# Rewriting the opening steps of a routed mixture-of-experts kernel, with the weight scale applied last

## The chip, the cores and the metric

The kernel runs on one core of one Trainium2 chip. The metric is the device time of one execution in microseconds (us); lower is better. The core has TensorE (PE), VectorE (DVE), ScalarE (ACT), GpSimd (POOL) and SyncE (SP, a queue for transfers), each with its own in-order queue; they wait for each other by semaphores.

## The reference, cut to what matters

```
x = x + layernorm(attn(layernorm(x), W1, b1, w2, b2, Wc, bc))      # x: 16 batches, 512 tokens, 128
x = x + layernorm(ffn(layernorm(x), keys, w1, b1, w2, b2, rw, rb)) # 16 experts, 4 chosen, F = 512

def attn(x):                       def ffn(x):
    h = tanh(x @ W1.T + b1)            logits = -dist2(x, keys) + x @ rw.T + rb
    s = h @ w2.T + b2                  topv, topi = top_k(logits, 4)
    e = exp(s - max(s))                w = softmax(topv)
    ctx = cumsum(e*x) / cumsum(e)      hidden = gelu(x @ w1[e].T + b1[e])
    return tanh([ctx, x] @ Wc.T + bc)  return sum over chosen e of w * (hidden @ w2[e].T + b2[e])
```

## The kernel before, in words

There are three stages.

**Routing stage.** One round per batch of 512 tokens (4 blocks of 128, `BT`). Every engine has a function `step(s)` that calls its own part of several batches: attention of batch s and routing of batches some steps earlier. On TensorE a step is `hidden(s)`, `b2_rows(s-3)`, `scores_row(s)`, `project(s)`, `turn_w`, `turn_xn(s-2)`, `scores_col(s)`, `route_logits(s-2)`, `turn_x(s+1)`, `cumulate(s)`, `turn_w`, `turn_wsel(s-2)`, `ranks(s-2)` (L978 to L996). VectorE (L1379 to L1402) makes the statistics, `combine` (weighted sums by their denominators plus the projection), the routing (`choose`, `weights`, `places`) and `norms`, which takes the reciprocal square root of three groups of layer norms by three Newton steps of three instructions, each waiting for the one before. ScalarE (L745 to L777) makes the tanh, exp and the normed values (`norm1`, `norm3`).

The weights of the experts are split in the same rounds into a high and a low half-precision part: TensorE turns one 128x512 piece into the one buffer `psN` (`turn_w`), ScalarE writes the high part (`split_w`, L737), VectorE the low part (`split_w`, L1297), and only then may TensorE turn the next piece (`wlo_ready`). 32 pieces pass, two per round, one in the middle of the step and one late. The scale of the split is a power of two from the largest square of the weights: `square` on ScalarE (eight groups of two experts), `bounds_of_weights`, an all-reduce over partitions on GpSimd (L552), `scales_of_weights` on VectorE.

GpSimd scatters each batch's rows into per-expert regions of DRAM, 16 indirect transfers per batch, in the order of batches. Row buffers are four; batch b waits for the rows of batch b-4 to have landed.

**Expert stage.** 144 tiles of 256 rows. SP loads a tile, TensorE turns it and multiplies it with the first and second weights of its expert in three half-precision products, ScalarE applies gelu and the routing weight, VectorE splits the hidden values, GpSimd returns the rows by two indirect transfers per tile. VectorE's `choice(n)` waits for the return of tile n-4. The scatters of batches 14 and 15 are mixed into the first 96 returns, one scatter to three tiles (L578 to L583).

**Tail.** For each batch TensorE sums the four picked rows, VectorE adds them to `R` (L1507) and makes the last layer norm in groups of batches (`NORM_GROUPS`, `norm_steps`), ScalarE applies it, GpSimd adds it to `X` (L592), SP stores it.

In the opening, ScalarE's queue loads W1, Wc and the small vectors; TensorE waits for all eight transfers (`attn_in`, L845) and turns the attention weights.

Of the kernel before, what the change touches and what calls it, by code (L numbers as in the profile page):

```python
# [53 lines left out]

def full_tiles(b):
    return (T * K * (b + 1) - E * (SLOTS - 1) + SLOTS - 1) // SLOTS


LN_BOUND_SQ = 130.0

# [42 lines left out]
def norm_steps(v, c, stats, rstd, nmr, scr, last, shift=None):  # L103
# [4 lines left out]
    v.tensor_tensor(total, me, mo, ALU.add).then_inc(c.sem, c.step())  # L108
    v.tensor_tensor(diff, me, mo, ALU.subtract).then_inc(c.sem, c.step())
    v.tensor_tensor(q, m2e, m2o, ALU.add).then_inc(c.sem, c.step())  # L110
    v.wait_ge(c.sem, c.now())
    v.tensor_scalar(q, q, 1.0 / D, EPS, ALU.mult, ALU.add).then_inc(c.sem, c.step())
    v.tensor_tensor(diff, diff, diff, ALU.mult).then_inc(c.sem, c.step())
    v.wait_ge(c.sem, c.now())
    v.scalar_tensor_tensor(var, diff, 0.25, q, ALU.mult, ALU.add).then_inc(c.sem, c.step())
    v.wait_ge(c.sem, c.now())
    v.tensor_scalar(y.bitcast(I32), var.bitcast(I32), -0.5, float(0x5F3759DF), ALU.mult, ALU.add).then_inc(c.sem, c.step())
    for n in range(3):
        v.wait_ge(c.sem, c.now())
        v.tensor_tensor(a, y, y, ALU.mult).then_inc(c.sem, c.step())  # L120
        v.wait_ge(c.sem, c.now())
        v.scalar_tensor_tensor(a, a, -0.5, var, ALU.mult, ALU.mult).then_inc(c.sem, c.step())
        v.wait_ge(c.sem, c.now())
        v.scalar_tensor_tensor(rstd if n == 2 else y, a, 1.5, y, ALU.add, ALU.mult).then_inc(c.sem, c.step())
# [3 lines left out]
    else:  # L128
        v.scalar_tensor_tensor(nmr, total, -0.5, rstd, ALU.mult, ALU.mult).then_inc(c.sem, c.step())
        v.wait_ge(c.sem, c.now())  # L130
        v.tensor_tensor(nmr, nmr, shift, ALU.add).then_inc(last, 1)


NORM_STEPS = 17


def build(nc, x, W1, b1, w2, b2, Wc, bc, keys, fw1, fb1, fw2, fb2, rw, rb, out):
# [7 lines left out]
    with ExitStack() as ctx:  # L145
# [20 lines left out]
        with ExitStack() as work:  # L166
# [65 lines left out]
            ln = [s1(f"ln{u}", [P, 2, 3 * BT]) for u in range(2)]  # L232
            neg_sq = [s1(f"neg_sq{u}", [P, BT]) for u in range(2)]
# [98 lines left out]
            X_CUTS = (0, BT, 2 * BT, 24, 44, NT)  # L332
            x_in = [sem(f"x_in{q}") for q in range(len(X_CUTS) - 1)]
            attn_in = sem("attn_in")
            route_in = sem("route_in")
# [120 lines left out]
            with nc.Block() as block:  # L456
                @block.sync
                def _(sp):
# [6 lines left out]
                    for m in range(GROUPS):  # L465
                        e = slice(2 * m, 2 * m + 2)
                        sp.dma_start(raw1[:, e].rearrange("p e (c d) -> p e c d", c=FC), w1_src[:, e]).then_inc(raw_in[m], 16)
                        sp.dma_start(raw2[:, e], w2_src[:, e, :]).then_inc(raw_in[m], 16)
                        if m == 3:
                            load_x(2)  # L470
                    load_x(3)
# [59 lines left out]
                def _(pool):  # L531
# [19 lines left out]
                    pool.wait_ge(bounds_in, 1)  # L551
                    pool.partition_all_reduce(bound_all[:], bound[:], P, bass.bass_isa.ReduceOp.max).then_inc(bounds_all, 1)  # L552

# [22 lines left out]
                    for b, j, k in scatters[:ahead]:  # L576
                        scatter(b, j, k)
# [22 lines left out]
                def _(act):  # L600
                    for dst, src in ((W1n[:], W1), (Wcn[:], Wc), (w2_col[:], w2.rearrange("a n -> n a")),
# [5 lines left out]
                        act.dma_start(dst, src).then_inc(attn_in, 16)  # L607
# [3 lines left out]
                    def square(m):  # L611
# [3 lines left out]
                        unused = normed_2[:].rearrange("p u t d -> p (u t d)").bitcast(BF16).rearrange("p (a f) -> p a f", a=2)  # L615
# [29 lines left out]
                    def tanh_h(b):  # L645
                        if not 0 <= b < NB:
                            return
                        act.wait_ge(h_psum, b + 1)
                        if b >= 2:
# [37 lines left out]
                    def norm3(b):  # L687
                        if not 0 <= b < NB:
                            return
                        act.wait_ge(ln_ready, b + 2)  # L690
# [3 lines left out]
                        u = (b + 1) % 2  # L694
                        for t in range(BT):
                            ins = act.activation(normed[b % 2][:, t, :], X[:, b * BT + t, :], ACT.Identity,  # L696
                                                 bias=ln[u][:, 1, BT + t:BT + t + 1], scale=ln[u][:, 0, BT + t:BT + t + 1])
# [39 lines left out]
                    def split_w(a, e):  # L737
                        if not 0 <= e < E:
                            return
                        if a == 0 and e == 0:  # L740
                            act.wait_ge(scales_set, 1)
                        act.wait_ge(wT_psum, 2 * e + a + 1)
                        act.activation((W1S, W2S)[a][:, e, 0, :], psN[:], ACT.Copy, scale=scales[:, a:a + 1]).then_inc(whi_ready, 1)

# [801 lines left out]
```

## Time and profile before

| | us |
|---|---|
| median of 3 runs (lowest, highest) | 883.23 (882.79, 886.16) |
| profiled execution, its span | 888.41, 886.5 |
| first hidden matmul of batch 0 | 14.78 |
| first scatter on GpSimd | 74.85 |
| end of `norms(2)`, `norms(16)` | 78.8, 323.8 |
| first load of expert rows | 346.03 |
| last expert matmul, about | 806 |
| TensorE's last sum ends, about | 860.9 |

Times inside the kernel count from the start of the span of the profiled execution. PE is the matmul side of TensorE, PEld its weight loads. In a timeline row the first number is the start, the second the duration, then engine, line, instruction, and in brackets the idle time ahead of it and what ended it. A row with x2 or more merges neighbours.

### The profile page before, as it was taken

The page shows a single profiled execution, that of the slowest core. Times are in us where ns is not written, and L with a number is a line of the kernel's source. Part 1 is how long each engine was busy: PE and PEld are TensorE (multiplying, and loading weights), DVE is VectorE, ACT ScalarE, POOL GpSimd, SP SyncE. Part 2 cuts the span into 40 slices and gives each one's busy share as a digit, 9 for nine tenths or more (in the row PEclk, how much of TensorE's full clock was granted, in tenths as well). Part 3 has the DMA queues.
Part 4 walks back from the last instruction along what each step waited for, and adds up shares of the span by engine and source line. Part 5 has one row for each costly group of instructions (what it writes and reads, how often), then busy time and mean ns, then how long its engine had stood idle before and what let it go on. Part 6 is the DMA issues. An engine that isn't in the chain of part 4 may idle for free.

```text
span 886.5 us, 27125 instructions
## 1 busy us (share of the span) xinstructions
PE 755.3 (85%) x7025; PEld 581.2 (66%) x7026; DVE 721.6 (81%) x2549; ACT 601.6 (68%) x1507; POOL 580.3 (65%) x581
## 2 busy tenths in 40 slices
PE   4888888888888644999999999999999999989980
PEld 1565555555555432888888888888888889875430
DVE  5358888888888864999998898999899999974774
ACT  4645555555655431988988889888888899871451
POOL 2004777777777777777777777777777766663342
PEclk9998998899889755999999999999999999999995
DMA  9900111111111113444332333333332322248931
GB/s 270 309 3 34 58 61 58 57 58 61 58 58 61 58 57 97 141 145 128 98 97 93 97 97 97 98 95 95 98 95 94 99 90 74 76 163 315 349 95 47
DMA packets 92378, 93.83 MB, mean 106 GB/s; under 512 B 13073, under 2 KB 72058, under 8 KB 92328
## 3 DMA queue, kind: packets, MB, share of 16 engines
q1 hardware_dynamic: 74080, 57.31, 21.6%
q0 software_dynamic: 17568, 35.77, 11.0%
q8 instruction: 16, 0.26, 0.1%
q10 hardware_dynamic: 680, 0.22, 0.1%
q14 instruction: 34, 0.28, 0.1%
HBM read 50.87 MB, written 44.45 MB: 108 GB/s over the span
## 4 chain that ended last, share of the span: by engine, by line
PE 58%; DVE 17%; issue 9%; ACT 8%; DMA 3%; POOL 3%; ACTq 1%; DVEq 0%; SPq 0%; POOLq 0%
PE psU L1033 7%; PE bank L914 7%; PE psU L1035 6%; PE psU L1034 6%; PE bank L1049 6%; PE bank L1051 5%; PE bank L1053 5%; PE bank L1086 3%; PE bank L1017 3%; PE psU L1086 2%; PE bank L939 2%; DVE outs L1221 2%; POOL expert_out L566 2%; ACT outs L696 2%; DMA expert_out<-xproj,back 2%
## 5 line engine op out<-in xcount | busy, mean ns | idle before, releaser
L566 POOL DMA_INDIRECT expert_out<-xproj,back x288 | 300.3, 1043 | 103.3 <-issue 80.9
L558 POOL DMA_INDIRECT dispatch<-rows_all,place x256 | 254.1, 992 | 99.8 <-issue 77.8
L1049 PE MATMUL bank<-W2S,hT 128*128 x1152 | 159.0, 220 | 4.9 <-issue 2.1
L1033 PE MATMUL psU<-xT,W1S 128*128 128x256 f16 x576 | 158.6, 275 | 3.8 <-issue 1.6
L1051 PE MATMUL bank<-W2S,hT 128*128 x1152 | 159.1, 220 | 0.0
L1053 PE MATMUL bank<-W2S,wctx 128*128 x1152 | 158.6, 219 | 0.0
L1034 PE MATMUL psU<-xT,W1S 128*128 128x256 f16 x576 | 158.0, 274 | 0.0
L1035 PE MATMUL psU<-xT,W1S 128*128 128x256 f16 x576 | 157.9, 274 | 0.0
L790 ACT ACTIVATE xn<-psU,b1T,unscale 128x256 f32<-128x256 f32 x288 | 139.3, 564 | 25.6 <-DVE wctx L1464 10.6
L790 ACT ACTIVATE xT<-psU,b1T,unscale 128x256 f32<-128x256 f32 x288 | 139.4, 563 | 17.4 <-issue 8.0
L1464 DVE SCALAR_TENSOR_TENSOR wctx<-xn,scales,hT 128x512 f16<-128x512 f32 x144 | 108.2, 752 | 5.1
L1464 DVE SCALAR_TENSOR_TENSOR wctx<-xT,scales,hT 128x512 f16<-128x512 f32 x144 | 108.2, 751 | 5.1
L1049 PEld LDWEIGHTS bank<-W2S,hT 128*128 128x128 f16 x1152 | 88.8, 98 | 17.6 <-issue 11.1
L806 ACT ACTIVATE xproj<-bank,meta 128x128 f32<-128x128 f32 x288 | 91.3, 379 | 5.8 <-PE bank L1053 5.8
L1053 PEld LDWEIGHTS bank<-W2S,wctx 128*128 128x128 f16 x1152 | 88.3, 98 | 0.0
L1051 PEld LDWEIGHTS bank<-W2S,hT 128*128 128x128 f16 x1152 | 85.2, 98 | 0.7
L1462 DVE TENSOR_SCALAR hT<-xn,scales 128x512 f16<-128x512 f32 x144 | 75.9, 527 | 7.0 <-ACT xn L790 3.5
L1462 DVE TENSOR_SCALAR hT<-xT,scales 128x512 f16<-128x512 f32 x144 | 70.5, 489 | 2.8 <-PE bank L1053 2.7
L1033 PEld LDWEIGHTS psU<-xT,W1S 128*128 x576 | 56.1, 97 | 25.0 <-issue 11.0
L798 ACT ACTIVATE xT<-bank 128x256 f32<-128x256 f32 x144 | 57.7, 401 | 21.2 <-PE bank L1017 20.1
L1017 PE MATMUL bank<-ident,rows 128*128 128x128 f16 x576 | 56.5, 221 | 18.2 <-issue 11.1
L1035 PEld LDWEIGHTS psU<-xT,W1S 128*128 x576 | 56.6, 98 | 7.5
(272 smaller groups left out, 1344.6 us busy)
## 6 DMA issues: line engine op xcount, KB each, us to landing
rows<-dispatch SPq DMA_DIRECT2D x144, 144.0 KB
W1S<-expert_out SPq DMA_DIRECT2D x6, 1024.0 KB, 13.2
expert_out<-xproj,back POOLq DMA_INDIRECT x288
W1S<-in_L_ffn_w_dram SPq DMA_DIRECT2D x8, 512.0 KB, 7.1
W2S<-in_L_ffn_w_dram SPq DMA_DIRECT2D x8, 512.0 KB, 8.7
dispatch<-rows_all,place POOLq DMA_INDIRECT x256, 2.3
W2S<-expert_out SPq DMA_DIRECT2D x4, 1024.0 KB, 14.6
out_dram<-X SPq DMA_DIRECT2D x16, 256.0 KB, 2.3
```

The source lines that it names most:

```text
L558: pool.indirect_dma_start(dispatch[:, :], bass.IndirectOffsetOnAxis(ap=place[u][:, j * K + k:j * K + k + 1], axis=0), rows[u][:, j, :], No ...
L566: pool.indirect_dma_start(expert_out[:, :], bass.IndirectOffsetOnAxis(ap=back[q][:, s:s + 1], axis=0), y[q][:, s, :], None, bounds_check=l ...
L790: ins = act.activation(act_h[u][:, cc, :], psU[u][:, cc, :], ACT.Gelu, bias=b1T[:, bass.ds(e * FC + cc, 1)], scale=unscale[:, 0:1])
L806: ins = act.activation(y[q][:, s, :], psY[s][:, 0:D], ACT.Copy, scale=meta[q][:, 2 * s + 1:2 * s + 2])
L1033: pe.matmul(psU[u][:, cc, :], wh, hi, start=True, stop=False)
L1034: pe.matmul(psU[u][:, cc, :], wh, lo, start=False, stop=False)
L1035: ins = pe.matmul(psU[u][:, cc, :], wl, hi, start=False, stop=True)
L1049: pe.matmul(psY[s][:, 0:D], h_hi[u][:, cc, rows_of[s]], wh, start=(cc == 0), stop=False)
L1051: pe.matmul(psY[s][:, 0:D], h_hi[u][:, cc, rows_of[s]], wl, start=False, stop=False)
L1053: ins = pe.matmul(psY[s][:, 0:D], h_lo[u][:, cc, rows_of[s]], wh, start=False, stop=(cc == FC - 1))
L1462: v.tensor_scalar(h_hi[u][:, s, :], act_h[u][:, s, :], scales[:, 2:3], None, ALU.mult).then_inc(c.sem, c.step())
L1464: v.scalar_tensor_tensor(h_lo[u][:, s, :], act_h[u][:, s, :], scales[:, 2:3], h_hi[u][:, s, :], ALU.mult, ALU.subtract).then_inc(h_ready.s ...
```

## The change

- `norms` and `norm_steps`: the three Newton steps become one step of higher order and one plain one, seven serial instructions instead of nine; in `norm_steps`, which serves the start and the tail, the TENSOR_TENSOR instructions become SCALAR_TENSOR_TENSOR ones with a factor of 1.0.
- TensorE starts with 32 fp32 matmuls of ones; the attention weights are awaited without the small vectors, which have a semaphore of their own.
- The first three steps of every engine are written out. Batch 0 is normed alone (`norm_solo`) and routed after `combine(1)` instead of after `combine(2)`. The eight `square`s are spread over these steps.
- The weight pieces start later: `split_order` gives each step its piece in the middle, its late piece and, in three steps, an extra one at the end of the step.
- Bounds and scales are made in step 2 of VectorE instead of step 0; GpSimd's all-reduce stands between the scatters of batches 0 and 1.
- The routing weight no longer carries the factor `unscale[:, 3:4]`; the last addition of the tail applies it.
- The loads of X are cut at batches 2, 4 and 8, and two of them go out earlier.

```diff
+def split_order(s):
+    if not 0 <= s < NB - 1:
+        return None, None, None
+    if s == 0:
+        return None, 0, None
+    n = 2 * s - 1 + min(s - 1, 3)
+    return n, n + 1, n + 2 if s <= 3 else None
...
+WARM_UP = 32
...
 def norm_steps(v, c, stats, rstd, nmr, scr, last, shift=None):
-    v.tensor_tensor(total, me, mo, ALU.add).then_inc(c.sem, c.step())
+    v.scalar_tensor_tensor(total, me, 1.0, mo, ALU.mult, ALU.add).then_inc(c.sem, c.step())
...
-    for n in range(3):
-        v.wait_ge(c.sem, c.now())
-        v.tensor_tensor(a, y, y, ALU.mult).then_inc(c.sem, c.step())
-        v.wait_ge(c.sem, c.now())
-        v.scalar_tensor_tensor(a, a, -0.5, var, ALU.mult, ALU.mult).then_inc(c.sem, c.step())
-        v.wait_ge(c.sem, c.now())
-        v.scalar_tensor_tensor(rstd if n == 2 else y, a, 1.5, y, ALU.add, ALU.mult).then_inc(c.sem, c.step())
+    v.scalar_tensor_tensor(a, y, 1.0, y, ALU.mult, ALU.mult).then_inc(c.sem, c.step())
+    v.wait_ge(c.sem, c.now())
+    v.scalar_tensor_tensor(a, a, 1.0, var, ALU.mult, ALU.mult).then_inc(c.sem, c.step())
+    v.wait_ge(c.sem, c.now())
+    v.scalar_tensor_tensor(a, a, -10.0 / 3.0, a, ALU.add, ALU.mult).then_inc(c.sem, c.step())
+    v.wait_ge(c.sem, c.now())
+    v.scalar_tensor_tensor(y, a, 5.0, y, ALU.add, ALU.mult).then_inc(c.sem, c.step())
...
@@ gpsimd
-                    pool.wait_ge(bounds_in, 1)
-                    pool.partition_all_reduce(bound_all[:], bound[:], P, bass.bass_isa.ReduceOp.max).then_inc(bounds_all, 1)
...
                     for b, j, k in scatters[:ahead]:
+                        if b == 1 and j == 0 and k == 0:
+                            pool.wait_ge(bounds_in, 1)
+                            pool.partition_all_reduce(bound_all[:], bound[:], P, bass.bass_isa.ReduceOp.max).then_inc(bounds_all, 1)
                         scatter(b, j, k)
@@ scalar: end of batch 0, batches 1 and 2
+                    tanh_h(1)
+                    square(2)
+                    norm1(2)
+                    exp_scores(1)
+                    weigh(1)
+                    copy_xproj(1)
+                    copy_xT(2)
+                    norm3(0)
+                    high_xn(0)
+                    copy_xnT(0)
+                    tanh_out(1)
+                    exp_gaps(0)
+                    copy_wselT(0)
+                    square(3)
+                    square(4)
+
+                    tanh_h(2)
+                    square(5)
+                    norm1(3)
...
                     def step(s):
+                        mid, late, extra = split_order(s - 4)
...
-                        split_w(0, s - 2)
+                        split_w(late)
+                        split_w(extra)
@@ tensor
+                    pe.wait_ge(ones_set, 1)
+                    for _ in range(WARM_UP):
+                        pe.matmul(psL[:, 0:P], ones[:], ones[:], start=True, stop=True)
                     pe.wait_ge(masks, 8)
-                    pe.wait_ge(attn_in, 16 * 8)
+                    pe.wait_ge(attn_in, 16 * 2)
...
+                    hidden(1)
+                    scores_row(1)
+                    scores_col(1)
+                    project(1)
+                    turn_x(2)
+                    cumulate(1)
+                    turn_xn(0)
+                    route_logits(0)
+                    turn_wsel(0)
+                    ranks(0)
...
                     def step(s):
+                        mid, late, extra = split_order(s - 3)
...
-                        turn_w(0, s - 1)
+                        turn_w(late)
                         turn_wsel(s - 2)
                         ranks(s - 2)
+                        turn_w(extra)
@@ vector
+                    stats3(0)
+                    norm_solo()
+                    read_route()
+                    stats1(3)
+                    combine(1)
+                    low_xn(0)
+                    stats2(1)
+                    choose(0)
+                    weights(0)
+                    places(0)
+                    norms(1)
+                    row_max(2)
+                    residual(1)
...
                     def step(s):
+                        mid, late, extra = split_order(s - 2)
...
                         norms(s + 1)
-                        split_w(0, s)
+                        split_w(late)
                         row_max(s + 2)
...
                         residual(s + 1)
+                        split_w(extra)
...
-                            v.tensor_tensor(R[:, at, :], psS[b % 4], R[:, at, :], ALU.add).then_inc(z_ready, 1)
+                            v.scalar_tensor_tensor(flat, psS[b % 4].rearrange("p t d -> p (t d)"), unscale[:, 3:4], flat,
+                                                   ALU.mult, ALU.add).then_inc(z_ready, 1)
```

## Rows read from the trace of the kernel before

**Rows 1.** the page's part 1, whole span: busy time, share of the span, instructions.
```profile
PE 755.3 (85%) x7025; PEld 581.2 (66%) x7026; DVE 721.6 (81%) x2549; ACT 601.6 (68%) x1507; POOL 580.3 (65%) x581
```

**Rows 2.** busy time by windows: engines, then clock, DMA share and GB/s.
```profile
62.00:63.00 1.00, 1.00 (x4) 0.79 (x3) 1.00 (x6) 0.81 (x3) 0.00 (x0) 0.50 0.00 0
...
200.00:250.00 50.00, 42.11 (x198) 28.41 (x197) 42.73 (x216) 27.24 (x70) 38.11 (x40) 0.86 0.17 59
...
300.00:320.00 20.00, 9.24 (x49) 7.25 (x49) 14.77 (x78) 6.62 (x15) 15.26 (x16) 0.59 0.17 57
...
600.00:700.00 100.00, 95.97 (x1279) 85.28 (x1278) 91.39 (x228) 87.74 (x224) 77.58 (x74) 1.00 0.31 97
```

**Rows 3.** timeline of one round: start us, us, engine and line.
```profile
76.58 0.17 DVE L1256 TENSOR_TENSOR scr<-scr 128x12 f32<-128x12 f32 x1
...
78.47 0.16 DVE L1263 SCALAR_TENSOR_TENSOR nmr<-scr,ln 128x4 f32<-128x4 f32 x1
...
78.62 0.16 DVE L1266 SCALAR_TENSOR_TENSOR ln<-scr,ln 128x8 f32<-128x8 f32 x1
...
78.81 1.65 ACT L696 ACTIVATE outs<-X,ln 128x128 f32<-128x128 f32 x4 [3.07 <-DVE ln L1266]
...
78.81 0.74 DVE L1302 SCALAR_TENSOR_TENSOR W1S<-bank,scales,W1S 128x512 f16<-128x512 f32 x1
...
79.70 0.63 PE L975 MATMUL bank<-ident,W2S 128*128 128x128 f32 x4 [0.81 <-DVE W1S L1302]
...
323.59 0.16 DVE L1266 SCALAR_TENSOR_TENSOR ln<-scr,ln 128x8 f32<-128x8 f32 x1
```

**Rows 4.** timeline of GpSimd and the step that releases it.
```profile
74.85 1.20 POOL L558 DMA_INDIRECT dispatch<-rows_all,place  x1 [22.01 <-DVE place L1377]
...
92.53 0.42 DVE L1377 TENSOR_REDUCE place<-spare 128x16 uint32<-128x256 f32 x1
...
362.47 0.96 POOL L558 DMA_INDIRECT dispatch<-rows_all,place  x1 [0.30 <-issue]
...
655.38 1.01 POOL L558 DMA_INDIRECT dispatch<-rows_all,place  x1 [0.30 <-issue]
```

**Rows 5.** timeline of the expert stage: first output; tiles 8, 96 and 120.
```profile
359.83 0.71 ACT L806 ACTIVATE xproj<-bank,meta 128x128 f32<-128x128 f32 x2
...
382.03 0.17 DVE L1479 TENSOR_SCALAR back<-meta 128x2 uint32<-128x2 f32 x1
...
658.35 0.17 DVE L1479 TENSOR_SCALAR back<-meta 128x2 uint32<-128x2 f32 x1
...
730.24 0.17 DVE L1479 TENSOR_SCALAR back<-meta 128x2 uint32<-128x2 f32 x1
```

**Rows 6.** timeline of TensorE, opening and start of the experts.
```profile
42.23 3.78 PE L903 MATMUL psU<-WcT,xT 128*128 128x256 f32 x8
...
50.91 2.77 PE L914 MATMUL bank<-wctx,ones 128*128 128x384 f32 x6
...
59.45 1.13 PE L881 MATMUL psU<-hT,w_neg 128*128 128x512 f32 x2 [1.62 <-ACT hT L651]
...
76.89 2.00 PE L903 MATMUL psU<-WcT,xT 128*128 128x256 f32 x8
...
350.94 0.39 PE L1033 MATMUL psU<-xT,W1S 128*128 128x256 f16 x1 [0.49 <-ACT xT L798]
...
355.14 0.27 PE L1033 MATMUL psU<-xT,W1S 128*128 128x256 f16 x1
```

**Rows 7.** timeline of the tail, VectorE and GpSimd.
```profile
854.08 0.69 DVE L1507 TENSOR_TENSOR R<-bank,R 128x512 f32<-128x512 f32 x1 [0.27 <-PE bank L1086]
...
855.60 1.27 POOL L592 TENSOR_TENSOR X<-X,R 128x512 f32<-128x512 f32 x1 [0.27 <-ACT R L838]
...
855.78 1.12 DVE L108 TENSOR_TENSOR zscr<-zstats 128x8 f32<-128x8 f32 x1
...
858.66 0.17 DVE L117 TENSOR_SCALAR zscr<-zscr 128x8 int32<-128x8 int32 x1
```

More of the change, by code:

```diff
@@ L125, in norm_steps @@
+    v.wait_ge(c.sem, c.now())
+    v.scalar_tensor_tensor(a, a, -27.0 / 1024.0, var, ALU.mult, ALU.mult).then_inc(c.sem, c.step())
+    v.wait_ge(c.sem, c.now())
+    v.scalar_tensor_tensor(rstd, a, 9.0 / 16.0, y, ALU.add, ALU.mult).then_inc(c.sem, c.step())
     v.wait_ge(c.sem, c.now())
@@ L976, in turn_w @@
                         ins.then_inc(wT_psum, 1)
+                    turn_x(0)
+                    hidden(0)
+                    setup_b2()
+                    scores_row(0)
+                    scores_col(0)
+                    project(0)
+                    turn_x(1)
+                    cumulate(0)
+                    setup_route()
+                    hidden(1)
[8 more added lines that the diff above has]
+                    ranks(0)
+                    hidden(2)
+                    scores_row(2)
+                    project(2)
+                    scores_col(2)
+                    turn_x(3)
+                    cumulate(2)
                     def step(s):
+                        mid, late, extra = split_order(s - 3)
                         hidden(s)
@@ L1132, in _ @@
                     ins.then_inc(bias_set, 1)
+                    v.wait_ge(b2_turned, 1)
+                    v.tensor_copy(b2_col[:], psL[:, 0:1]).then_inc(c.sem, c.step())
+                    v.wait_ge(c.sem, c.now())
                     def setup_route():
@@ L1377, in places, with norm_solo @@
                             v.tensor_reduce(place[u][:].rearrange("p (j k) -> p j k", k=K), picked[:], AX.X, ALU.add).then_inc(rows_ready, 1)
+                    def norm_solo():
+                        norm_steps(v, c, stats[:, BT:2 * BT], ln_solo[:, 0], ln_solo[:, 1], scr[:, :, 0:BT], solo_ready)
+                        v.tensor_tensor(neg_solo[:], ln_solo[:, 0], ln_solo[:, 0], ALU.mult).then_inc(c.sem, c.step())
+                        v.wait_ge(c.sem, c.now())
+                        v.tensor_scalar(neg_solo[:], neg_solo[:], D * EPS, -float(D), ALU.mult, ALU.add).then_inc(c.sem, c.step())
+                    row_max(0)
+                    setup_route()
+                    stats1(2)
+                    combine(0)
+                    stats2(0)
+                    norms(0)
+                    row_max(1)
+                    residual(0)
+                    stats3(0)
[11 more added lines that the diff above has]
+                    residual(1)
+                    stats1(4)
+                    stats3(1)
+                    combine(2)
+                    stats2(2)
+                    norms(2)
+                    row_max(3)
+                    residual(2)
                     def step(s):
+                        mid, late, extra = split_order(s - 2)
                         stats1(s + 3)
                         stats3(s)
-                        if s == 0:
+                        if s == 2:
                             bounds_of_weights()
```

182 lines of the change are left out of this document (104 added, 78 removed).

## The prediction

> **What bounds the kernel now.** I read the page first, then the busy time by windows, then the timelines of the engines, and last the waits and the chain. The page gives no engine over 85% [rows 1]; the windows show why: a routing stage (to 346 us) in which TensorE and VectorE are both some 85% busy in bursts, an expert stage (to 806) in which TensorE is busy 95% and more, and a tail [rows 2]. The change touches the first, and by way of GpSimd's queue and a helper the other two.
>
> *Routing stage.* It goes round once per batch, and the ring is serial: weighted sums on TensorE (`cumulate`), `combine`, `tanh_out`, `stats2`, `norms`, then `norm3`, `turn_xn`, `copy_xnT`, `route_logits`, and the next `cumulate`. I take the end of `norms` as the mark E. E of norms(2) is at 78.8, where ScalarE starts `norm3` and VectorE the late split; TensorE's `turn_w` waits for that split and runs at 79.7. E of norms(16) is at 323.8, so 14 rounds took 245 us, 17.5 each [rows 3]. Note what TensorE does while VectorE runs `norms`: `hidden`, `b2_rows`, `scores_row`, `project`. That overlap is what the sum below turns on.
>
> *GpSimd.* It waits 22.0 us for the first row numbers, until 74.9, and then issues scatters back to back (1.26 us start to start); a batch is 16. From 362.5 it mixes one scatter with six returns (L580 to L583), and 31 such groups take 655.38 - 362.47 = 292.9 us, 9.45 each, for 3 tiles [rows 4]. The tiles go at that pace: tile 8 to tile 96 took 276.3 us, 25.1 per 8; tile 96 to tile 120, with no scatter left, 71.9, 24.0 per 8 [rows 5]. So GpSimd sets the pace of tiles 8 to 96. But returns cannot start before there is output: the first was ready at 360.5 [rows 5] and sent one scatter after 362.5, at 363.7 [rows 4]. And a tile may be at most four ahead of its return (VectorE's `choice` waits for it), a cushion that the three-tile groups use up within some 27 tiles. Only these 3.1 us of lateness can be won.
>
> *Clock.* The first 59 us ran at half clock whatever the windows say: `project` took 3.78 us at 42.2 and 2.00 at 76.9 [rows 6]. A window with TensorE busy 84% reads 0.86, one with 46% reads 0.59 [rows 2], between 1.2 GHz (0.5) and 2.4.
>
> **The change, part by part.**
>
> *Opening steps (warm-up matmuls, attention weights awaited alone, squares spread, batch 0 routed after combine(1)).* At full clock: 32 fp32 warm-up matmuls from 1.0 us. Six fp32 instructions over 1536 columns took 2.77 us cold [rows 6], so one 128-wide matmul (two instructions, 256 columns) costs 0.46 cold and half of it warm. Four cold microseconds and the rest warm end at 10.8, all cold at 15.5. First `hidden` at 12.9 (14.8 before). Then, by the durations that these groups took at full clock (project 2.0 for its second part, the rest half of their cold time): hidden 1.1, tanh 0.9, score rows 1.1, maximum 0.8, score columns 0.9, project 2.6, weigh 1.3, cumulate 3.5: combine(0) at 25.2. Next combine 1.3, tanh 0.7, stats 0.9, norms 3.0, row_max 0.8, columns 0.9 (here they stand ahead of `project` and wait for `norms`), project 2.6, weigh 1.3, cumulate 3.5: combine(1) at 40.2. Then combine, tanh and stats 2.9, choose 3.2, weights and their copy 1.4, square(3) and square(4) at 2.2 each ahead of tanh_h(2), 0.8, rows 1.1, project 2.6, columns 0.9, weigh 1.6, cumulate 3.5: combine(2) at 62.6. With 6.4 more, E of norms(2) is 69.2. All cold adds 1.0 + 1.0 + 0.7 + 2.2 + 2.9, some 7.5, per step: 91. TensorE would be 55 to 74% busy here, between the two windows (46% and 84%), so I read off a clock of 0.65 to 0.78: 44 to 70% of the time cold [rows 2]. 58% of 22 is 12.8, and E is at 82.0: **+3.2** on 78.8 (bounds -9.6 and +12).
>
> *Norm steps.* Nine serial steps of the square root lie between 76.58 and 78.47, 0.21 us each [rows 3]; seven are left. (Ahead of them one instruction goes, but none of the waits.) That makes 0.4 per round, on the ring, 14 times: **-5.6**. Scale and bounds moved into step 2 (eight small steps after combine(3), one split fewer): **+0.8**. The all-reduce now stands between scatters of batch 0 and 1; GpSimd is idle there anyway (below), as its bounds come some 9 us before the row numbers of batch 1. The earlier loads of X end a wait of VectorE for batch 2 that lay beside TensorE's `project`, and cost SP no more issues.
>
> *Splits.* Sixteen experts by two halves still pass the one buffer psN; three are now extra ones, at the end of steps s = 4, 5, 6 on TensorE. There `turn_w(extra)` waits until VectorE has split the `late` one, and that stands behind `norms`. Behind this waiting instruction are the next hidden, b2_rows, scores_row and project, and on ScalarE tanh_h, copy_b2 and norm3 queue behind the extra copy. Their cover is gone: TensorE stands from combine to E + 0.8, nearly 7 us, and comes back cold. From E: late split 0.8; turn_w to 1.95; hidden to 4.0; b2_rows, the clock rising on the way as it did 4 us after the experts began [rows 6], to 5.6; scores_row to 6.7; project to 9.3; VectorE's row_max, residual and extra split to 9.5; next turn_w to 10.2; turn_xn to 10.8; copy to 11.4; logits to 12.7; choose to 16.1; split and weights to 17.6; combine, tanh, stats, norms 5.9: 23.5 against 17.0. Three times 6.5 is **+19.5**. Warm throughout it is 4.8 each (14.5), cold throughout 11 (33). At the far end one split moves from the middle to the end of step 16, 0.74 on VectorE behind a copy of 0.68: **+1.5**.
>
> Routing stage: 3.2 - 5.6 + 0.8 + 19.5 + 1.5 = **+19.4**; the table at 365.4 instead of 346.0.
>
> *GpSimd.* Batch 0's numbers come at about 58 instead of 74.6, but batch 1's only at E + 12.6 + 1.5 = 96 (92.9 before), so the queue gains nothing from the early batch, gets batches 4 and 5 late (160, 184), and starts mixing at about 369. The output of tile 0 is at 380, so its lateness goes: **-3.1**, and 0 if the routing stage ends within 4 us of where it did.
>
> *Tail.* The weight scale in the last addition costs 0.74 for 0.69 [rows 3, 7], beside TensorE's sums but for the last two. After TensorE's end the chain holds three norm groups of VectorE. In them six small steps took 1.1 to 1.25 us instead of 0.17, each ending with a GpSimd addition: the one of 855.78 at 856.90, where the addition begun at 855.60 ended at 856.87 [rows 7]. They are TENSOR_TENSOR or TENSOR_SCALAR. Shorter chains give 3 x 0.5 = **-1.5**. The change rewrites nearly all as SCALAR_TENSOR_TENSOR; no such step lies under an addition in the trace. If it doesn't wait it saves a further 3.9 (six waits of about 1.0 us, 5.9, less some 2.0 that the one TENSOR_SCALAR left in each group keeps); I take the row nearest in form, TENSOR_TENSOR with two SBUF inputs, which waits.
>
> The Trainium skill says on its page "SBUF — State Buffer", section "Who interferes with whom", that a VectorE instruction with two SBUF inputs contends with a GpSimd one that reads SBUF, whatever its opcode. By that rule the rewriting wins nothing under the additions and the sum below stays 14.8; if it is wrong for the new form it is 10.9. The rows agree for TENSOR_TENSOR; for the new form none shows it.
>
> Sum: 19.4 - 3.1 - 1.5 = **+14.8**. On the profiled execution (888.4) that is 903.2; that execution's time, 1.9 us more than its span, lies 5.2 above the median of the runs, so on the median of 883.2 I say **898**.
>
> **Rivals.** *Clock holds.* If the clock stays at 2.4 GHz after the warm-up, the opening is 12.8 shorter and the extras 5.0: -3.0, or 880. For it: 32 dense matmuls; against: after 1.6 us idle ahead of 59.45 [rows 6] it read 0.50 at 62 [rows 2]. It decides once over three quarters of the opening is warm. 0.12.
> *Extras are hidden.* If the extra turn doesn't hold `hidden` back past E, 19.5 goes, and with GpSimd as the bound (+0.6) and the tail -1.5 it gives -1, or 882; together with a warm opening GpSimd starts batch 1 at 83 instead of 95.4: -13.5, or 870. Against: in-order queues. 0.17.
> *Cold throughout.* Opening +12, extras 33: 37, or 920. 0.08.
> *The new form doesn't wait in the tail*: 3.9 less, 894, inside my case and 0.4 of its chance.
> My case, 888 to 909, has 0.58; 0.05 is left for others.
>
> **Numbers.** Likeliest 898. The range 874 to 912 leaves out the coldest and the warmest ends; that of my case alone stands above. A measurement of this kernel tells about 0.5% (4.4 us). Slower: 0.56 of my case, 0.08 cold, 0.02 of others: 0.66. Faster: half of the first rival (0.06), 0.10 of the second, 0.04 of the rest: 0.20. Same: 0.14.
>
> **What would show it.** Gaps of 5 us and more on TensorE before a `turn_w` transpose in three rounds from about 110 to 190 us, with rounds of 23 us; other rounds of 17. `project` at 2.0 or 3.8 us in the opening. GpSimd idle between batches 0 and 1. First return sent at once after its output. In the tail, small VectorE steps of 0.17 or 1.1 under additions. It goes wrong if `hidden` runs before E in those three rounds, or the opening ends before 73.

## The result and the profile after

The changed kernel takes 896.26 us in the median (892.21 to 897.77, four runs) against 884.69 (882.79 to 890.00) of the kernel before on the same chip: ratio **1.0109 [1.0079, 1.0139]**: slower by 1.1%, with an interval that leaves out 1. Its profiled execution took 894.78 us, its span is 892.9. That execution lies 1.5 below its median and the one of before 3.7 above, so from profile to profile there are only 6.4 us. The terms below are compared in this measure, in which the prediction said +14.8. Of the eight executions of the reordered opening below, two of 899 us and more count as slow and are left out of its ratio; with them its mean would be 2.1 us higher.

The page's part 1 and the row of TensorE's granted clock in 40 slices (in tenths of full speed), after:

```profile
PE 757.4 (85%) x7089; PEld 586.1 (66%) x7090; DVE 713.2 (80%) x2493; ACT 602.9 (68%) x1507; POOL 581.9 (65%) x581
...
PEclk9857886899899855899999999999999999999995
```

The 64 more matmul instructions and the 56 fewer of VectorE are the change's own; no engine's busy time says why it is slower [rows 1]. The milestones do (us):

| | before | after | shift |
|---|---|---|---|
| first `hidden` | 14.8 | 12.3 | -2.5 |
| end of `norms(2)` | 78.8 | 76.3 | -2.5 |
| `norms(4)` | 114.7 | 112.7 | -2.0 |
| `norms(7)`, behind the three extra pieces | 168.3 | 183.8 | +15.5 |
| `norms(16)` | 323.8 | 332.4 | +8.6 |
| first load of expert rows | 346.0 | 355.8 | +9.8 |
| tile 0 | 357.9 | 367.2 | +9.3 |
| tile 143 | 803.9 | 811.9 | +8.0 |
| end of the span | 886.5 | 892.9 | +6.4 |

All of the loss comes in three rounds (23.0, 25.9 and 22.3 us for 17.9 on average before); the nine rounds after them win back 6.9.

Of the first 2.5 us some 2.0 are not the change's. TensorE's first matmul waited for the small vectors to land, in the kernel before until 11.57 and in that kernel with short norm steps alone, whose loads are the same, until 9.55; there the first `hidden` stands at 12.8. The two waits, before and with the short steps:

```profile
11.57 0.45 PE L846 MATMUL bank<-ident,spare 128*128 128x128 f32 x1 [11.57 <-DMA bc<-in_L_attn_bc_dram]
```
```profile
9.55 0.45 PE L850 MATMUL bank<-ident,spare 128*128 128x128 f32 x1 [9.55 <-DMA bc<-in_L_attn_bc_dram]
```

Timelines of TensorE and VectorE at the end of `norms(5)`, after:

```profile
128.84 0.63 PE L1047 MATMUL bank<-ident,W2S 128*128 128x128 f32 x4 [0.26 <-DVE W1S L1412]
...
136.60 1.08 PE L1047 MATMUL bank<-ident,W1S 128*128 128x128 f32 x4 [6.84 <-DVE W2S L1412]
137.48 1.92 PE L944 MATMUL psU<-xT,W1T 128*128 128x512 f32 x2
...
144.29 3.78 PE L974 MATMUL psU<-WcT,xT 128*128 128x256 f32 x8
```
```profile
135.53 0.15 DVE L1375 SCALAR_TENSOR_TENSOR ln<-scr,ln 128x8 f32<-128x8 f32 x1
...
135.72 0.74 DVE L1412 SCALAR_TENSOR_TENSOR W2S<-bank,scales,W2S 128x512 f16<-128x512 f32 x1
```

TensorE has issued the late piece's transposes and its ranks, and then its next instruction is the extra `turn_w` (L1047): it waits 6.84 us until VectorE has split the late piece (L1412), which stands behind `norms`. Only then come `hidden` (L944) and, at half clock, a `project` of 3.78 us. Before, `hidden` and `project` ran while VectorE made `norms`; the end of `norms(5)` there:

```profile
130.06 2.00 PE L903 MATMUL psU<-WcT,xT 128*128 128x256 f32 x8
```
```profile
131.79 0.16 DVE L1266 SCALAR_TENSOR_TENSOR ln<-scr,ln 128x8 f32<-128x8 f32 x1
```

GpSimd, after:

```profile
51.34 1.10 POOL L580 DMA_INDIRECT dispatch<-rows_all,place  x1 [45.11 <-DVE place L1486]
...
80.85 0.71 POOL L601 PARTITION_ALL_REDUCE bound_all<-bound  x1 [9.47 <-DVE bound L1274]
92.56 1.20 POOL L580 DMA_INDIRECT dispatch<-rows_all,place  x1 [11.00 <-DVE place L1486]
...
158.17 0.96 POOL L580 DMA_INDIRECT dispatch<-rows_all,place  x1 [3.83 <-DVE place L1486]
...
180.45 0.96 POOL L580 DMA_INDIRECT dispatch<-rows_all,place  x1 [2.12 <-DVE place L1486]
...
370.91 1.40 POOL L588 DMA_INDIRECT expert_out<-xproj,back  x1 [3.71 <-ACT xproj L869]
```

Batch 0 goes 23.5 us earlier than before [rows 4], and then the queue stands idle, but for the all-reduce, until batch 1's numbers are there, at 92.56: the early batch buys nothing. Batches 4 and 5 find the queue empty, and the first return is sent as soon as its output is there.

The tail, VectorE and GpSimd, after:

```profile
864.91 1.12 DVE L128 SCALAR_TENSOR_TENSOR zscr<-zscr 128x8 f32<-128x8 f32 x1
866.07 0.17 DVE L130 TENSOR_SCALAR zscr<-zscr 128x8 int32<-128x8 int32 x1
...
868.92 0.74 DVE L1656 SCALAR_TENSOR_TENSOR R<-psU,unscale,R 128x512 f32<-128x512 f32 x1
...
870.84 1.24 DVE L124 SCALAR_TENSOR_TENSOR zscr<-zstats 128x4 f32<-128x4 f32 x1
...
872.50 1.12 DVE L130 TENSOR_SCALAR zscr<-zscr 128x4 int32<-128x4 int32 x1
```
```profile
864.75 1.26 POOL L617 TENSOR_TENSOR X<-X,R 128x512 f32<-128x512 f32 x1 [0.27 <-ACT R L901]
...
882.56 1.26 POOL L617 TENSOR_TENSOR X<-X,R 128x512 f32<-128x512 f32 x1 [4.14 <-ACT R L901]
```

The new form waits under the additions as the old one did [rows 7]: the step of 864.91 ends at 866.03, the addition begun at 864.75 at 866.01.

### The profile page after: what moved, and what is told of

It reads as the page before. It is cut to its first block, busy times and chain, and to the rows that moved or that the text cites. A ratio compares the mean times of both kernels' runs of the same rounds, so it can differ in the third digit from the quotient of the medians.

```text
span 892.9 us, 27199 instructions
## 1 busy us (share of the span) xinstructions
PE 757.4 (85%) x7089; PEld 586.1 (66%) x7090; DVE 713.2 (80%) x2493; ACT 602.9 (68%) x1507; POOL 581.9 (65%) x581
## 3 DMA queue, kind: packets, MB, share of 16 engines
q1 hardware_dynamic: 74848, 57.31, 21.7%
## 4 chain that ended last, share of the span: by engine, by line
PE 64%; DVE 18%; issue 7%; ACT 5%; POOL 2%; DMA 2%; SPq 0%; DVEq 0%; ACTq 0%; POOLq 0%
PE psU L1135 7%; PE bank L1151 7%; PE bank L1153 6%; PE psU L1137 6%; PE psU L1136 6%; PE bank L1155 6%; PE bank L985 4%; PE bank L1119 4%; PE bank L1188 3%; PE psU L1188 2%; PE bank L1010 2%; DVE outs L1324 2%; PE psU L974 2%; POOL expert_out L588 1%; DVE stats L1333 1%
## 5 line engine op out<-in xcount | busy, mean ns | idle before, releaser
L580 POOL DMA_INDIRECT dispatch<-rows_all,place x256 | 254.2, 993 | 138.9 <-issue 76.2
L1610 DVE TENSOR_SCALAR hT<-xT,scales 128x512 f16<-128x512 f32 x144 | 72.3, 502 | 3.5 <-PE bank L1155 3.0
L1119 PE MATMUL bank<-ident,rows 128*128 128x128 f16 x576 | 56.4, 221 | 17.6 <-issue 10.3
## 6 DMA issues: line engine op xcount, KB each, us to landing
W2S<-expert_out SPq DMA_DIRECT2D x4, 1024.0 KB, 14.6
```

The source lines that it names most:

```text
L580: pool.indirect_dma_start(dispatch[:, :], bass.IndirectOffsetOnAxis(ap=place[u][:, j * K + k:j * K + k + 1], axis=0), rows[u][:, j, :], No ...
L1119: ins = pe.transpose(psX[u][:, part, s * P:(s + 1) * P], rows2h[q][:, s, part * D:(part + 1) * D], ident16[:])
L1610: v.tensor_scalar(h_hi[u][:, s, :], act_h[u][:, s, :], scales[:, 2:3], None, ALU.mult).then_inc(c.sem, c.step())
```

## The experiments

All were timed beside the kernel before on the same chip, in three groups on three chips; the ratio is to it, and what an edit is worth is given as the difference of two ratios, each of which has an interval of 0.2 to 0.4%. Times inside a kernel are from one profiled execution of it. "E" is the end of `norms`, as in the prediction.

**The changed kernel again.** Nothing is edited.

> The changed kernel as it is, to compare the others with on one chip. Both theories: ratio to the kernel before 1.008 to 1.014. The profile again shows three rounds of 22 to 26 us between the ends of norms(4) and norms(7), the others near 16.8.

Ratio 1.0122 [1.0091, 1.0152], span 896.5. E of norms(2) at 76.2, the three rounds 25.7, 22.2, 25.7 (sum 73.5), E of norms(16) at 335.3, first load 358.7. The three rounds differ by 2.4 us in sum from the first profile, with a granted clock of 0.75 for 0.80 over them. The opening repeats to 0.1 us here, but that is chance: in two kernels below in which it is the same but for at most one small wait (the pieces behind the last round, six extra pieces) E of norms(2) is at 74.3 and 77.6. A shift of the opening of less than some 3 us in one profile shows nothing. This kernel is the yardstick for those that follow.

**The extra pieces behind the last round.**

```diff
 def split_order(s):
-    n = 2 * s - 1 + min(s - 1, 3)
-    return n, n + 1, n + 2 if s <= 3 else None
+    return 2 * s - 1, 2 * s, None
...
+                    turn_w(2 * E - 3)
+                    turn_w(2 * E - 2)
+                    turn_w(2 * E - 1)
```

The last three lines stand behind TensorE's steps (the third behind the matmul of the table), and their splits on ScalarE and VectorE likewise.

> The three extra pieces of the weights are taken out of the rounds and turned and split behind the last round, beside the table. Theory 1 (an extra turn holds hidden, scores and project back past norms, 6.5 us a round): the three rounds fall to about 17, norms(16) ends near 313 instead of 332, the end costs some 3 more; GpSimd then becomes the bound (batch 1 still starts at 92.6), so that the whole gains only about 10 us on the changed kernel: ratio to the kernel before about 1.000 (0.995 to 1.004). Theory 2 (the three rounds are long for the clock, and the pieces cost only their own 2 us each wherever they stand): norms(16) no more than 6 us earlier, ratio 1.006 or more.

0.9993 [0.9968, 1.0018], span 880.4. The rounds 4 to 7 take 18.4, 16.8 and 16.0 us, E of norms(16) is at 311.3. From there to the first load it is 30.1 us instead of 23.4, so a piece costs 2.2 us behind the rounds and 6.7 to 7.5 within them (three rounds of 51.2 us here, of 71.2 and 73.5 in the two profiles of the changed kernel). Moving the three is worth 1.29% or 11.4 us by the ratios: the whole loss of the change. The page's part 4, the chain that ended last by engine, of this kernel:

```profile
PE 41%; POOL 28%; issue 15%; DVE 7%; ACT 4%; DMA 3%; SPq 0%; ACTq 0%; DVEq 0%; POOLq 0%
```

and of the changed one:

```profile
PE 64%; DVE 18%; issue 7%; ACT 5%; POOL 2%; DMA 2%; SPq 0%; DVEq 0%; ACTq 0%; POOLq 0%
```

At the end of `norms(16)` this kernel is 21.2 us ahead of the first profile of the changed one, at the first load 14.4 and at tile 143 12.4 (24.0, 17.3 and 16.0 against the second). The first step down is the pieces themselves, 6.7 us. The second is GpSimd: with the three rounds mended the chain goes through it, and its queue runs from 89.12 on without a pause.

**The opening reordered.**

```diff
-                    square(3)
-                    square(4)
                     tanh_h(2)
+                    square(3)
+                    square(4)
@@ tensor
-                    scores_col(1)
                     project(1)
+                    scores_col(1)
```

> Only the opening: square(3) and square(4) behind tanh_h(2) instead of ahead of it, project(1) ahead of scores_col(1). Theory 1: the squares hold the third batch by about 3 us and project(1) by some 3 more, so norms(2) ends at 71 to 73 instead of 76.3, and all behind it moves with it: 3 to 5 us faster than the changed kernel, ratio about 1.006. Rival (the opening is set by TensorE's half clock, which comes back with any gap): norms(2) at 75 to 78, no gain.

1.0057 [1.0020, 1.0093], E of norms(2) at 72.8, below all four profiles with the short norm steps, the warm-up and the opening as it was (74.3 to 77.6); in the two kernels below that have this opening too it is at 74.5 and 69.7. ScalarE's tanh of batch 2 (L680) and TensorE behind it, this kernel:

```profile
51.68 0.69 ACT L680 ACTIVATE hT<-psU,b_col 128x512 f32<-128x512 f32 x1 [1.84 <-PE psU L944]
```
```profile
52.42 2.08 PE L952 MATMUL psU<-hT,w_neg 128*128 128x512 f32 x2 [0.78 <-ACT hT L680]
```

and the changed one:

```profile
54.17 0.67 ACT L680 ACTIVATE hT<-psU,b_col 128x512 f32<-128x512 f32 x1
```
```profile
54.88 2.08 PE L952 MATMUL psU<-hT,w_neg 128*128 128x512 f32 x2 [3.18 <-ACT hT L680]
```

The two squares ahead of the tanh (four instructions of 1.04 us and as many short reads, from 49.81 to 54.17) keep TensorE 2.4 us longer. The other 1.1 us of the 3.6 come behind that, with `scores_col(2)` at 0.95 us for 1.71.

**Only `project(1)` ahead of `scores_col(1)`.**

```diff
-                    scores_col(1)
                     project(1)
+                    scores_col(1)
```

> The changed kernel with only project(1) ahead of scores_col(1), the squares as they are. Theory: project(1) runs while VectorE still does norms(0), some 2.5 us earlier, so combine(1) and norms(2) are 2 to 3 us earlier than 76.3; the rest of what the reordered opening gave (norms(2) at 72.8) is the squares'. Ratio 1.009. Rival: nothing, as combine(1) waits for batch 0's norms on VectorE.

1.0098 [1.0071, 1.0125], E of norms(2) at 76.4, as in the changed kernel and not the 2 to 3 us earlier that were expected. Scores in this kernel (L952 to L959):

```profile
30.03 1.72 PE L952 MATMUL psU<-hT,w_neg 128*128 128x512 f32 x2 [1.10 <-ACT hT L680]
...
32.63 3.78 PE L974 MATMUL psU<-WcT,xT 128*128 128x256 f32 x8
36.21 1.71 PE L959 MATMUL psU<-w_col,hT 128*128 128x1 f32 x8
```

The wait of 2.72 us for the maximum is gone, but this execution was late before it came to the edit, with `hidden(1)` at 27.80 instead of 25.62. Then the row of scores took 1.72 us for 1.12, the weighted sums behind 39.44 took 2.07 and 2.77 for 1.17 and 1.46, and combine(1) came at 45.3 instead of 42.6. From `hidden(1)` to E of norms(2) it took 48.6 us; the four profiles of the opening as it was took 48.6 to 50.7, the three of the reordered opening 43.8 to 46.7. So most of the gain of the reordered opening is not this edit's. That it is the squares' is a conclusion by exclusion: they were not moved alone.

**Both edits.** The extra pieces behind the rounds and the opening reordered, by the two diffs of those kernels together.

> The edits of the last two together. Theory 1: three rounds near 17, norms(2) near 72, norms(16) near 309, GpSimd the bound from batch 1 on; 14 us faster than the changed kernel, ratio about 0.996 (0.990 to 1.000). Theory 2: no more than 6 us faster than the changed kernel, ratio 1.004.

0.9904 [0.9874, 0.9935]: faster than the kernel before. The two edits add up by the ratios: the opening is worth 0.65% beside the extra pieces in place and 0.89% with them gone. The profiled execution (span 884.8) doesn't show it, with E of norms(2) at 74.5 and behind it a round of 22.7 at a granted clock of 0.65; it lies 7.9 us above its own median.

**The kernel before with the short norm steps alone.** `norms` and `norm_steps` are those of the change. Their square root in short, each product one instruction (nine in series become seven):

```diff
-    for n in range(3):
-        a = y * y; a = -0.5 * a * var; y = (a + 1.5) * y
+    a = y * y; a = a * var; a = (a - 10/3) * a; y = (a + 5) * y
+    a = y * y; a = -27/1024 * a * var; rstd = (a + 9/16) * y
```

> The kernel before with only the shorter norm steps of the change (norms and norm_steps). Theory 1: 0.4 to 0.6 us less in each of 16 rounds, but GpSimd, back to back from 74.9 on, sets when the returns of the experts start, so the rounds' 6 to 8 us are mostly kept from the end; what is left is GpSimd's own earlier start (under 1 us) and 1.5 us of the tail: ratio 0.996 to 0.999. Rival (the rounds set the end): 0.990 to 0.993.

0.9974 [0.9950, 0.9998]. In the profile E of norms(16) is at 311.5, 12.3 us earlier, and 0.5 us a round of it is from rounds 2 to 16 (237.7 us for 245.0); of the 5.0 in the opening 2.0 are the small vectors that landed earlier. The first load comes at 339.57 (6.5 earlier), and then the first eight tiles take 28.3 us instead of 24.2 [rows 5]: GpSimd, which starts 4.5 us earlier and then never waits, lets 3.8 us of it through to tile 143. The chain of this kernel:

```profile
PE 45%; POOL 26%; issue 14%; DVE 6%; ACT 4%; DMA 3%; ACTq 1%; SPq 0%; DVEq 0%; POOLq 0%
```

**The changed kernel with the old norm steps.** The edit above, reversed.

> The changed kernel with the old, longer norm steps back in. Here the table comes late and GpSimd waits for it, so the rounds are the bound: each of 16 rounds is 0.4 to 0.6 us longer, the tail 1.5: 8 to 10 us slower than the changed kernel, ratio to the kernel before 1.020 to 1.024. Rival (the steps are hidden): no more than 3 us slower, 1.014.

1.0228 [1.0197, 1.0259]; E of norms(16) at 344.2, first load 367.54. The same edit is worth 0.26% on the kernel before and about 1.1% (9.4 us) here, where GpSimd has slack and the rounds set the end. Rounds 7 to 16 took 155.0 us against 148.6: 0.7 a round.

**Without the warm-up matmuls.**

```diff
-WARM_UP = 32
+WARM_UP = 0
```

> The changed kernel without the 32 warm-up matmuls. The first hidden no later (12.3). Theory (the clock of the first batch comes from the warm-up): project(0) takes 3.8 instead of 2.8 us, combine(0) is at 31 to 32 instead of 25.4, and with cold batches behind it norms(2) ends at 82 to 84 instead of 76.3; 5 to 7 us slower than the changed kernel, ratio about 1.018. Rival (the clock is lost in the gaps anyway): norms(2) within 2 us of 76.3.

1.0147 [1.0113, 1.0181]. combine(0) at 30.2 instead of 25.4, E of norms(2) at 81.5 instead of 76.3, E of norms(16) at 343.9. The profile shows 5 us; between the ratios there is only 0.25 to 0.4%, 2 to 3 us, less than the 5 to 7 expected and within the intervals. What the warm-up is worth in time stays open between these. The projection of batch 0, without and with the warm-up:

```profile
21.23 3.78 PE L974 MATMUL psU<-WcT,xT 128*128 128x256 f32 x8
```
```profile
17.64 2.84 PE L974 MATMUL psU<-WcT,xT 128*128 128x256 f32 x8
```

The warm-up does not settle this matmul group: in the other profiles that have it, the group took from 1.99 to 3.78 us.

**Six extra pieces instead of three.**

```diff
-    n = 2 * s - 1 + min(s - 1, 3)
-    return n, n + 1, n + 2 if s <= 3 else None
+    n = 2 * s - 1 + min(s - 1, 6)
+    if n > 31:
+        return None, None, None
+    return n, n + 1 if n < 31 else None, n + 2 if s <= 6 else None
```

One wait between two steps of `choose` was added with it.

> Six rounds with an extra piece instead of three, and three pieces fewer at the end of the stage. Theory 1: three more rounds of about 23.5 instead of 17, +19.5, less some 2 to 4 us at the end where rounds without pieces are shorter: 15 to 17 us slower than the changed kernel, ratio 1.028 to 1.032. Theory 2 (a piece costs its own 2 us wherever it stands): within 3 us of the changed kernel.

1.0359 [1.0327, 1.0391]. Six rounds of 25.8, 22.3, 25.7, 22.2, 25.6 and 26.5 us, then 18.4 and 16.2. TensorE at two of them:

```profile
210.13 1.09 PE L1049 MATMUL bank<-ident,W2S 128*128 128x128 f32 x4 [6.67 <-DVE W1S L1414]
...
235.75 1.09 PE L1049 MATMUL bank<-ident,W1S 128*128 128x128 f32 x4 [6.67 <-DVE W2S L1414]
```

Three more extra pieces cost 2.37% or 21 us by the ratios, 7 each, which is more than the 15 to 17 expected: the price of three extra pieces, paid a second time.

**The kernel before, with short norm steps and the warm-up.** The loads, the order of the steps and the pieces stay as before.

```diff
+                    pe.wait_ge(ones_set, 1)
+                    for _ in range(32):
+                        pe.matmul(psL[:, 0:P], ones[:], ones[:], start=True, stop=True)
```

> The kernel before with the shorter norm steps and the 32 warm-up matmuls, and nothing else of the change: order of the steps, squares and pieces as before. Theory (what the opening gains is the clock; routing batch 0 early brings nothing, as batch 1 sets GpSimd's queue): warm-up ends at 10.3, first hidden at 14 to 15, norms(2) at 68 to 70 instead of 73.7, first scatter at 64 to 66 instead of 70, from there GpSimd back to back; 4 to 6 us faster than with the short steps alone, ratio to the kernel before 0.991 to 0.994. Rival (the clock is lost again within the first batch): norms(2) at 72 or later, ratio 0.996 or more.

0.9942 [0.9923, 0.9961]. GpSimd's first scatter comes at 66.73 instead of 70.36 in the kernel with the short steps alone, and the end 2.7 us earlier (span 878.1 for 880.8), as if what counts where GpSimd sets the pace is when the first scatter goes; but E of norms(16) is 3.6 us earlier too, and the two are not told apart here. The projections of the first two batches, warm and cold:

```profile
17.44 1.99 PE L910 MATMUL psU<-WcT,xT 128*128 128x256 f32 x8
...
36.21 3.78 PE L910 MATMUL psU<-WcT,xT 128*128 128x256 f32 x8
```

The end of `norms(2)` here and in the changed kernel:

```profile
69.94 0.16 DVE L1279 SCALAR_TENSOR_TENSOR ln<-scr,ln 128x8 f32<-128x8 f32 x1
```
```profile
76.19 0.16 DVE L1375 SCALAR_TENSOR_TENSOR ln<-scr,ln 128x8 f32<-128x8 f32 x1
```

So with short norm steps and warm-up in both, the old order of the opening has E of norms(2) at 70.1 (72.3 in the kernel after this one) and the rewritten one at 74.3 to 77.6, and batch 1's first scatter goes at 87.75 instead of 92.56. Without the warm-up it is 73.7 against 81.5. The rewritten order, with batch 0 routed early and the squares in between, makes the opening longer.

**The same, and VectorE adds the last four batches itself.**

```diff
@@ gpsimd
-                    for b in range(NB):
+                    for b in range(12):
@@ vector, behind its last norm steps
+                    for b in range(12, NB):
+                        v.wait_ge(zn_ready, b + 1)
+                        at = slice(b * BT, (b + 1) * BT)
+                        v.tensor_tensor(X[:, at, :], X[:, at, :], R[:, at, :], ALU.add).then_inc(added_v, 1)
```

The stores of these four batches wait for VectorE instead.

> The kernel before with the shorter norm steps, the warm-up, and VectorE's own additions for the last four batches. Theory: 3 us less than without them, ratio 0.988 to 0.991. Rival: no different from before_warm.

0.9840 [0.9815, 0.9864], span 871.7, where the kernel without this edit stands at 0.9942 and 878.1: 1.0% or 9 us by the ratios, against the 3 us expected. From tile 143 to the end of the span it is 71.8 us instead of 80.8. VectorE here:

```profile
865.43 0.16 DVE L138 SCALAR_TENSOR_TENSOR ln<-ln,nmr 128x4 f32<-128x4 f32 x1
865.51 2.49 DVE L1537 TENSOR_TENSOR X<-X,R 128x512 f32<-128x512 f32 x4
```

and in the kernel with GpSimd's additions:

```profile
862.73 1.11 DVE L112 SCALAR_TENSOR_TENSOR zscr<-zscr 128x4 f32<-128x4 f32 x1
```
```profile
867.77 1.26 POOL L596 TENSOR_TENSOR X<-X,R 128x512 f32<-128x512 f32 x1 [3.94 <-ACT R L842]
```

**Everything together.** The extra pieces behind the rounds, the opening reordered, and the last four additions on VectorE: the three diffs above, on the changed kernel.

> The changed kernel with the pieces at the end and the opening reordered, and in the tail VectorE adds the last four batches to X itself, behind its own last norm steps; GpSimd adds twelve. Theory (a small VectorE step with two SBUF inputs waits for a running GpSimd addition whatever its opcode): the three steps of 1.1 us and more in the last two norm groups fall to 0.17, the last ScalarE and addition cost the same; 3 us off the tail, ratio 0.986 to 0.989. Rival (the long steps have another cause): they stay, ratio 0.990.

0.9844 [0.9819, 0.9870], span 867.3, faster than both kernels, and no different from the 0.9840 of the kernel before with its three small edits. In the two norm groups after the last addition of GpSimd every small step takes 0.16 or 0.17 us; one is left under that addition:

```profile
850.01 1.12 DVE L134 SCALAR_TENSOR_TENSOR zscr<-zscr 128x8 f32<-128x8 f32 x1
```
```profile
849.82 1.29 POOL L620 TENSOR_TENSOR X<-X,R 128x512 f32<-128x512 f32 x1 [0.27 <-ACT R L906]
```

## Why the prediction was right or wrong

The direction, the place of the loss and its mechanism were right; 898 was forecast and 896.3 measured. That nearness is partly luck. In the sum, made from profile to profile, +14.8 stood against +6.4. The forecast then took off 5.2 us because the profiled execution of before lay above its median, while the one of after lay 1.5 below its own. Between the medians of this comparison it is +11.6. The sizes that were off lie mostly in the routing stage.

| term | predicted | measured | how measured |
|---|---|---|---|
| opening, to E of norms(2) | +3.2 | -2.5 | 78.8 to 76.3 |
| rounds 2 to 4 (scales +0.8, norms -0.8) | 0 | +0.5 | 36.4 for 35.9 |
| three extra pieces, with three norms | +18.3 | +17.5 | 71.1 for 53.6 |
| rounds 7 to 16, norms | -3.6 | -6.9 | 148.6 for 155.5 |
| end of the routing stage | +1.5 | +1.2 | 23.4 for 22.2 to the first load |
| load to tile 143 (GpSimd) | -3.1 | -1.8 | 456.0 for 457.8 |
| tail | -1.5 | -1.6 | 81.0 for 82.6 |

*Extra pieces: right.* Rounds of 23.0, 25.9 and 22.3 for the 23.5 forecast, with TensorE's gap of 6.84 for "nearly 7". Three of them taken out of the rounds gave 11.4 us back, three more cost 21, both by the ratios. The difference between the two fits what the prediction also foresaw: without them GpSimd is the bound and keeps part of the gain, and the pieces cost 6.7 us at their new place.

*Opening: the mis-sized term, the largest miss (5.7 us).* All at full clock the prediction had E at 69.2 and added 12.8 for 58% of the steps at half clock. It came at 76.3, 7.1 above that base, which no run has tried. (By the prediction's own terms the base is 69.0, and the warm-up ends at about 10.3, as it did, not at 10.8.) combine(0) at 25.4 was as forecast (25.2), combine(1) came at 42.6 for 40.2, combine(2) at 70.8 for 62.6. The three stretches of this opening at half clock, and the whole of it, after:

```profile
18.80:22.20 3.40, 2.96 (x9) 2.09 (x9) 0.24 (x2) 1.63 (x6) 0.00 (x0) 0.52 1.05 330
32.40:39.20 6.80, 6.36 (x19) 4.29 (x19) 4.82 (x30) 1.86 (x7) 0.00 (x0) 0.51 1.09 327
46.10:70.00 23.90, 17.07 (x46) 10.16 (x46) 10.11 (x57) 15.72 (x35) 14.39 (x15) 0.50 0.12 44
12.30:76.30 64.00, 48.12 (x165) 29.44 (x166) 34.04 (x184) 36.73 (x82) 15.47 (x16) 0.73 0.59 176
```

The clock that was read off, 0.65 to 0.78, is what came: 0.73 over the whole, or 54% of the time at half clock, not 58%. That alone would make 11.8 of the 22 us, and 7.1 came. The failing step is therefore the multiplication: a share of the time was applied to the 22 us, which are what all the matmul work costs more when it is cold. A matmul at half clock lasts about twice as long (`project` 3.78 us for 2.00), so the share of the time at half clock is larger than the share of the work. TensorE was busy for 26.4 us in the three stretches and for 21.7 in the rest; the 26.4 are 13.2 at full clock, 38% of the work. 38% of 22 is 8.3, near the 7.1. This is an estimate from one trace, with all of TensorE's work counted as if it lay on the path, and no experiment was made for it alone. Idle time does not explain it: TensorE was idle for 23% of the cold stretches and 27% of the rest. What was warm and what cold is also read from the `project` groups behind the first, after:

```profile
33.92 3.78 PE L974 MATMUL psU<-WcT,xT 128*128 128x256 f32 x8
...
57.85 3.78 PE L974 MATMUL psU<-WcT,xT 128*128 128x256 f32 x8
...
74.76 2.00 PE L974 MATMUL psU<-WcT,xT 128*128 128x256 f32 x8
```

Against a profile of before in which the small vectors had landed 2.0 us earlier, as they did with the short norm steps alone, the opening would have gained only some 0.5 us and the term would be off by 3.7.

The rival "clock holds" fell with the two at 3.78.

*Norm steps: the mechanism right, the size too small.* 0.4 a round was nine small steps less two. The rounds give 0.77 (6.9 over nine; 0.65 in the second profile), 0.5 on the kernel before, 0.7 when the edit was reversed. The rest was not taken apart.

*Scales and the split's end:* as forecast, to 0.5 us.

*GpSimd:* the lateness of the first return did go: it was sent 3.2 us after its output [rows 4, 5], now at once. But from the first return to tile 8 it took 19.4 us instead of 18.3, and so 1.8 arrived, not 3.1. "The queue gains nothing from the early batch" is shown by the 11.00 us of idle ahead of 92.56.

*Tail:* as forecast. That the new form waits like the old was the point where the Trainium skill was weighed ("SBUF — State Buffer", section "Who interferes with whom": two SBUF inputs contend with GpSimd's reads, whatever the opcode). Four steps of the new form took 1.12, 1.12, 1.24 and 1.23 us in three groups, each to the end of an addition, so the trace agrees with the page, the sum that went by the rule was the right one, and the rival of 3.9 us less is out. The TENSOR_SCALAR of 872.50, with one SBUF tensor, took 1.12 us too; the one of before that lies under no addition takes 0.17 [rows 7].

*Rivals.* Extras hidden: refuted by the gaps; where their place was changed the kernel gave 0.9993, near the 0.9986 that its 882 would be. Cold throughout: refuted by `project` at 2.00 at 74.76.

## What to carry to other kernels

A piece of side work that is put between two links of a serial ring isn't priced by its own 2 us but by what queues behind its wait: here about 7 us each, since it held back the work that had covered VectorE's norms; behind the last round the same piece cost 2.2. Before shortening a stage, see which in-order queue has no pause in it: the same two fewer norm steps gave 0.26% where GpSimd was the bound and 1.1% where it had slack. And when a large change nets out near zero, undo its parts one by one: here the change with two of its orders altered gave 0.990, and with the last additions moved 0.984. The kernel before with only short norm steps, the warm-up and the moved additions gave 0.984 as well, so nothing that can be measured is left of what the rest of the change brought. And compare openings over several profiles: the same one ended between 74.3 and 77.6 us.

## What the runs showed of the hardware that wasn't expected

The last edit was meant to take the waits from the norm groups, and brought 9 us. 3.6 of them are that: TensorE's last sum to the last addition is 11.0 us for 14.6. The other 5.4 lie behind the last instruction. In all twelve profiles whose last addition is on GpSimd, the span ends 9.0 to 9.1 us behind it (877.45 to 886.5 before, 883.82 to 892.9 after, 869.03 to 878.1 with the warm-up, 875.70 to 884.8 with both edits, among others). Where VectorE makes it, with GpSimd done 12 us before, the span ends 3.7 us behind (868.00 to 871.7 and, with everything together, 863.65 to 867.3; the stores land in 2.3 us). What GpSimd does in these 9 us the traces don't show. The store alone doesn't need them, as the 3.7 us with the same store show.

Four additions on VectorE took 2.49 us, 0.62 each, for 1.26 to 1.29 us of one on GpSimd.

The granted clock of the first windows can fail as a record of the opening. For 20 to 60 us of the kernel before it reads 1.00 (next fence), while `project` at 42.23 took 3.78 us [rows 6]; the durations of one repeated matmul group tell the level. In the changed kernel the two agree: `project` at 33.92 and 57.85 lies in stretches that read 0.51 and 0.50.

```profile
20.00:40.00 20.00, 16.53 (x44) 10.80 (x44) 6.20 (x32) 14.14 (x30) 0.00 (x0) 1.00 1.06 315
40.00:60.00 20.00, 17.81 (x48) 10.94 (x46) 9.35 (x48) 9.17 (x22) 0.39 (x1) 1.00 0.22 61
```
